# Attention and experts on eight cores: the last pair's output in two banks by query halves, the first stage rearranged, new orders on all engines

**Trace summary.** One profiled execution on the slowest core, in us unless ns is written; L12 is line 12 of the kernel. 1 busy time (PEld: TensorE's weight loads), 2 busy tenths in 40 slices (PEclk: granted clock), 3 DMA queues, 4 the chain that ended last, 5 costly groups with the idle time before them and its releaser, 6 DMA issues.

```text
span 190.5 us, 4143 instructions; the slowest of 8 cores (187.1 to 190.5 us)
## 1 busy us (share of the span) xinstructions
PE 179.3 (94%) x1481; PEld 138.8 (73%) x1481; DVE 135.8 (71%) x348; ACT 139.2 (73%) x305; POOL 115.6 (61%) x167
## 2 busy tenths in 40 slices
PE   6896899999989999999999999999999999988983
PEld 2574677876777778797897889878898767666761
DVE  3746999997757787786868769774494955765474
ACT  3555778976769988479897778898967978187640
POOL 8649608589988593302960786509960288889820
PEclk9997999999999999999999999999999999999999
DMA  5642999950001055122440513161222311110101
GB/s 142 135 169 67 382 178 286 214 186 28 14 28 45 28 165 158 67 75 94 120 160 0 151 59 97 31 191 29 83 64 105 107 36 43 45 28 15 31 14 55
DMA packets 9172, 18.69 MB, mean 98 GB/s; under 512 B 1728, under 2 KB 3680, under 8 KB 8896
## 3 DMA queue, kind: packets, MB, share of 16 engines
q1 hardware_dynamic: 7136, 14.93, 26.6%
q0 software_dynamic: 1296, 3.02, 5.5%
q10 hardware_dynamic: 720, 0.48, 0.8%
HBM read 11.87 MB, written 6.55 MB: 97 GB/s over the span
## 4 chain that ended last, share of the span: by engine, by line
PE 56%; POOL 22%; DVE 6%; issue 6%; DMA 5%; ACT 2%; SPq 1%; POOLq 0%; DVEq 0%; ACTq 0%
PE scores L683 13%; PE ring L694 12%; POOL probs L531 9%; PE o_ps L721 8%; POOL w_ring L562 6%; PE ring L790 6%; PE ring L803 5%; DMA w_raw<-wv 5%; POOL xs L546 3%; PE ring L777 3%; POOL probs L525 3%; DVE probs L1058 3%; PE scores L648 1%; PE scores L649 1%; PE scores L653 1%
## 5 line engine op out<-in xcount | busy, mean ns | idle before, releaser
L531 POOL TENSOR_SCALAR probs<-probs,row_inv 128x1024 f32<-128x1024 f32 (+3 forms) x64 | 49.1, 772 | 42.4 <-DVE row_inv L1063 40.6
L920 ACT ACTIVATE probs<-probs,neg_max 128x512 f32<-128x512 f32 (+3 forms) x64 | 52.4, 821 | 13.0 <-DVE neg_max L1058 13.0
L1058 DVE CUSTOM_DVE_ANT_0 probs<-scores,mask 128x256 f32<-128x256 f32 (+3 forms) x64 | 50.6, 820 | 15.0 <-PE scores L683 14.9
L694 PE MATMUL ring<-ident,probs 128*128 128x128 f32 x288 | 38.8, 276 | 1.6 <-POOL probs L531 1.3
L683 PE MATMUL scores<-k_parts,q_parts 64*128 64x512 f32 (+1 forms) x288 | 35.6, 377 | 3.6 <-DVE neg_max L1058 1.8
L694 PEld LDWEIGHTS ring<-ident,probs 128*128 128x128 f32 x288 | 32.0, 141 | 7.5 <-POOL probs L531 3.1
L721 PE MATMUL o_ps<-turned,v_all 128*64 128x256 f32 (+2 forms) x448 | 35.6, 308 | 0.0
L683 PEld LDWEIGHTS scores<-k_parts,q_parts 64*128 64x128 f32 x288 | 23.6, 187 | 12.2 <-DVE neg_max L1058 4.7
L721 PEld LDWEIGHTS o_ps<-turned,v_all 128*64 128x64 f32 x448 | 24.2, 137 | 11.2 <-issue 4.3
L1067 DVE COPY turned<-ring 128x512 f32<-128x512 f32 x37 | 24.9, 686 | 8.4 <-PE ring L694 7.9
L892 ACT ACTIVATE turned<-ring 128x512 f32<-128x512 f32 x35 | 19.7, 595 | 9.1 <-PE ring L694 9.0
(11 more groups left out here) (151 smaller groups left out, 272.9 us busy)
## 6 DMA issues: line engine op xcount, KB each, us to landing
w_ring<-w SPq DMA_DIRECT2D x7, 514.0 KB, 7.4
tokens<-xs SPq DMA_DIRECT2D x10, 256.0 KB, 3.5
xs<-w_ring SPq DMA_DIRECT2D x2, 1024.0 KB, 11.4
ys<-xn SPq DMA_DIRECT2D x7, 256.0 KB, 2.5
ys<-third_result SPq DMA_DIRECT2D x3, 256.0 KB, 4.2
xs<-w_ring SPq DMA_DIRECT2D x1, 640.0 KB, 14.7
w_raw<-wv SPq DMA_DIRECT2D x2, 256.0 KB, 9.8
w_raw<-wm SPq DMA_DIRECT2D x1, 512.0 KB, 5.9
```

What stands on the lines that cost most here:

```text
L531: nc.gpsimd.tensor_scalar(at, at, inv, 1.0, ALU.mult, ALU.mult).then_inc(scaled, 1)
L694: last = nc.tensor.transpose(bank(*key)[:, b * P:(b + 1) * P], tile, ident[:, :])
L920: nc.scalar.activation(at, at, ACT.Exp, bias=neg_max[:, pair % 2, i:i + 1], scale=-1.0, accum_out=row_sum[:, pair % 2, i:i + 1]).then_inc( ...
L1058: nc.vector.tensor_tensor_reduce(probs_of(s, h), score_bank(s, h), masks[s % 2][:, T - width:T], -1.0, -2 * NEG, ALU.add, ALU.min, neg_max ...
```

**Old kernel.**

| | before |
|---|---|
| median of 3 runs | 191.84 us (190.88 to 192.12) |
| profiled execution, its own time | 192.26 us |
| its span, slowest core | 190.5 us (cores 187.1 to 190.5) |
| TensorE busy | 179.3 us, 94% |
| VectorE, ScalarE, GpSimd busy | 135.8, 139.2, 115.6 us |
| mean granted clock, slowest core | 0.991 |

**Computes.**

```python
xn = layernorm(x)                                   # x: 4 x 1024 x 128, f32
# attention over the 1024 rows of a batch entry, 16 heads of 64, causal
q, k, v = (einsum('btc,chd->bhtd', xn, w) for w in (query_mat, key_mat, value_mat))
w = where(causal, einsum('bhtd,bhzd->bhtz', q, k) * 8, -inf)
o = einsum('bhtz,bhzd->bhtd', softmax(w), v)
attn = o.transpose(0, 2, 1, 3).reshape(4, 1024, 1024) @ linear_m1
# experts: one shared, 31 routed, each 128 -> 128 -> 128, top 3
aff = softmax(xn @ Wr + br); vals, idx = top_k(aff, 3)
ffn = gelu(xn @ ws1 + bs1) @ ws2 + bs2 + xn
ffn += sum over the chosen e of gate_e * (gelu(xn @ We1[e] + Be1[e]) @ We2[e] + Be2[e])
out = x + attn + ffn
```

**Change tried.** Three parts. In the last pair the output is summed in two banks, one for each half of the queries (second half in `o_ps`, first half in a bank of the scores), and copy, low part, projection, addition and output transfer go by halves; `ox` is the second half's projection, at the end of TensorE's list. In the first stage the moments of all eight tiles are made together, five tiles are normalised on VectorE, two on ScalarE and one on GpSimd (four, two and two before), ScalarE rounds the first weights ahead of the deviations, the masks are made before the low parts of x, the value weights and `other` are issued from ScalarE's queue, and TensorE's idle matmuls are 22 of 512 columns, with none between the turns of x. Last, all four lists of order are new: the same words in another order, except that `mk` is gone from VectorE's list, `ve12` went from ScalarE to VectorE, `e` and `xe`/`ye` words change between these two, and `ox.7` is added. How the lists begin and end now:

The rest of the diff, without the lists:

```diff
-        DVE_TILES, ACT_TILES, POOL_TILES = (0, 1, 4, 5), (2, 6), (3, 7)
+        DVE_TILES, ACT_TILES, POOL_TILES = (0, 1, 3, 4, 5), (2, 6), (7,)
...
+        LAST_PAIR = PAIRS - 1
+        OF_HALF = (slice(OWN // 2, OWN), slice(0, OWN // 2))
+        LAST_O = (o_ps, scores[0][:, 0:BANK])
+        OPENS, CLOSES = (0, 6), (8, 7)
+        assert all(PE_AT["a", n, LAST_PAIR] < PE_AT["a", 8, LAST_PAIR] for n in range(7)) and PE_PROGRAM[-1][0] == "ox"
+        assert PE_AT["a", 8, LAST_PAIR] < PE_AT["a", 7, LAST_PAIR]
...
-            for n in range(2, len(WEIGHT_PARTS)):
+            for n in range(4, len(WEIGHT_PARTS)):
...
-            sp.dma_start(out[:, 0:OWN // 2], acc[:, 0:OWN // 2]).then_inc(out_done, DMA)
+            sp.dma_start(out[:, OF_HALF[0]], acc[:, OF_HALF[0]]).then_inc(out_done, DMA)
...
             for c in range(2):
-                pool.wait_ge(rstd_made, c + 1)
-                for n in of_half(POOL_TILES, c):
-                    nc.gpsimd.tensor_scalar(xn[:, n, :], x_sb[:, n, :], moments[:, n, 0:1], rstd[:, n:n + 1],
-                                            ALU.subtract, ALU.mult).then_inc(normed[c], 1)
                 lower_weights(c)
+            pool.wait_ge(rstd_made, 1)
+            for n in POOL_TILES:
+                nc.gpsimd.tensor_scalar(xn[:, n, :], x_sb[:, n, :], moments[:, n, 0:1], rstd[:, n:n + 1],
+                                        ALU.subtract, ALU.mult).then_inc(normed[n // SLOTS], 1)
             for c in range(2):
...
-                    last = nc.tensor.matmul(o_ps[h * DK:(h + 1) * DK, to:to + count],
+                    half = int(to < OWN // 2)
+                    into = LAST_O[half] if pair == LAST_PAIR else o_ps
+                    if pair == LAST_PAIR:
+                        first, final = n == OPENS[half], n == CLOSES[half]
+                    last = nc.tensor.matmul(into[h * DK:(h + 1) * DK, to:to + count],
...
-                nc.tensor.matmul(bank(*key)[:, :], high, o_high[:, :], start=True, stop=False)
-                nc.tensor.matmul(bank(*key)[:, :], low, o_high[:, :], start=False, stop=False)
-                nc.tensor.matmul(bank(*key)[:, :], high, o_low[:, :], start=False, stop=True).then_inc(ring_full, 1)
+                cols = OF_HALF[0] if pair == LAST_PAIR else slice(0, OWN)
+                nc.tensor.matmul(bank(*key)[:, cols], high, o_high[:, cols], start=True, stop=False)
+                nc.tensor.matmul(bank(*key)[:, cols], low, o_high[:, cols], start=False, stop=False)
+                nc.tensor.matmul(bank(*key)[:, cols], high, o_low[:, cols], start=False, stop=True).then_inc(ring_full, 1)
+
+            def project_out_last(pair):
+                to, cols = scores[1], OF_HALF[1]
+                pe.wait_ge(o_lowered, pair + 2)
+                high, low = (w[:, pair * C:(pair + 1) * C] for w in (wm_high, wm_low))
+                nc.tensor.matmul(to[:, cols], high, o_high[:, cols], start=True, stop=False)
+                nc.tensor.matmul(to[:, cols], low, o_high[:, cols], start=False, stop=False)
+                nc.tensor.matmul(to[:, cols], high, o_low[:, cols], start=False, stop=True).then_inc(ring_full, 1)
...
-            keep_busy(14, BANK)
-            keep_busy(12, P)
+            keep_busy(22, BANK)
             pe.wait_ge(consts_made, 2)
-            turn_x(0)
-            keep_busy(4, P)
-            turn_x(1)
-            keep_busy(4, P)
+            for c in range(2):
...
             act.dma_start(x_sb[:, SLOTS:KT, :], x[:, SLOTS:KT, :]).then_inc(x_in[1], DMA)
+            act.dma_start(other[:, :], other_bias).then_inc(other_in, DMA)
             load_weights(act, 0)
+            for n in range(2, 4):
+                load_weights(act, n)
             act.wait_ge(wr_zero, 2)
             act.dma_start(br_rows[:, 0:E], br.rearrange("(a e) -> a e", a=1).to_broadcast([P, E])).then_inc(br_in, DMA)
-            act.dma_start(other[:, :], other_bias).then_inc(other_in, DMA)
...
             def copy_o(pair):
-                act.wait_ge(o_summed, pair + 1)
                 if pair > 0:
                     act.wait_ge(ring_full, full("o", 0, pair - 1))
+                if pair == LAST_PAIR:
+                    for n, cols in enumerate(OF_HALF):
+                        act.wait_ge(o_summed, pair + 1 + n)
+                        nc.scalar.activation(o_high[:, cols], LAST_O[n][:, cols], ACT.Copy).then_inc(o_copied, 1)
+                    return
+                act.wait_ge(o_summed, pair + 1)
                 nc.scalar.activation(o_high[:, :], o_ps[:, :], ACT.Copy).then_inc(o_copied, 1)
 
...
-            deviations(0)
-            round_weights(0)
-            normalise(0)
-            deviations(1)
-            round_weights(1)
+            for n in range(2):
+                round_weights(n)
             act.wait_ge(wr_in, DMA)
             nc.scalar.activation(wr_high[:, :], wr_raw[:, :], ACT.Copy).then_inc(wr_rounded, 1)
-            normalise(1)
+            deviations()
+            normalise()
             high_x(0)
...
-                for half in range(2):
-                    cols = slice(half * OWN // 2, (half + 1) * OWN // 2)
-                    nc.vector.tensor_tensor(acc[:, cols], acc[:, cols], bank(*key)[:, cols], ALU.add).then_inc(result_made, 1)
+                for half, cols in enumerate(OF_HALF):
+                    made = bank(*key)
+                    if half == 1:
+                        dve.wait_ge(ring_full, len(USES) + 1)
+                        made = scores[1]
+                    nc.vector.tensor_tensor(acc[:, cols], acc[:, cols], made[:, cols], ALU.add).then_inc(result_made, 1)
 
             def low_o(pair):
+                if pair == LAST_PAIR:
+                    for n, cols in enumerate(OF_HALF):
+                        dve.wait_ge(o_copied, pair + 1 + n)
+                        nc.vector.tensor_tensor(o_low[:, cols], LAST_O[n][:, cols], o_high[:, cols].bitcast(F32), ALU.subtract).then_inc(o_lowered, 1)
+                    return
                 dve.wait_ge(o_copied, pair + 1)
                 nc.vector.tensor_tensor(o_low[:, :], o_ps[:, :], o_high[:, :].bitcast(F32), ALU.subtract).then_inc(o_lowered, 1)
 
...
+            for c in range(2):
+                statistics(c)
+            variances()
+            inverse_deviations()
+            normalise()
+            make_masks()
+            dve.wait_ge(wr_rounded, 1)
+            nc.vector.tensor_tensor(wr_low[:, :], wr_raw[:, :], wr_high[:, :].bitcast(F32), ALU.subtract).then_inc(wr_split, 1)
+            low_x(0)
+            low_x(1)
```

More of the change, by code:

```diff
@@ L40 @@
-POOL_ORDER = """ow lv3 lv2 rw4 lv4 rw5 lv5 z31.0 z30.0 z20.0 z21.0 z11.0 z10.0 st0 st1 z0.0 z1.0 st2 wl st3 rs st4 z30.1 z31.1 st5 z21.1 z20.1 st6 st7 z10.1 z11.1 st8 st9 z0.1 z1.1 st10 st11 z30.2 z31.2 z21.2 z20.2 z11.2 z10.2 z1.2 z0.2 z31.3 z30.3 z20.3 z21.3 z10.3 z11.3 gd0 z1.3 z0.3 gd1 gd2 z30.4 z31.4 z20.4 z21.4 gd3 gd4 z10.4 z11.4 gd5 z1.4 gd6 z0.4 z30.5 gd7 z31.5 z21.5 z20.5 gd8 z10.5 z11.5 gd9 z0.5 z1.5 gd10 z31.6 z30.6 z21.6 gb0 z20.6 gb1 gb2 z10.6 z11.6 gb3 gb4 gb5 z1.6 z0.6 gb6 gb7 z30.7 gb8 z31.7 z20.7 z21.7 gb9 z11.7 z10.7 gb10 gb11 z0.7 z1.7"""
+PE_ORDER = """ka.0 q.0 kb.0 lg s3.0 v12 v11 v13 v0 v6 v1 s2.0 v15 v9 v7 s1.0 v10 v14 v8 rk v3 s0.0 ov v4 v5 v2 t2.0 kb.1 t0.0 ka.1 t8.0 t3.0 q.1 a0.0 a3.0 a2.0 t4.0 t5.0 t1.0 s3.1 a5.0 gt a4.0 a1.0 s2.1 t6.0 t7.0 xt0 a6.0 s1.1 s0.1 a7.0 a8.0 kb.2 ka.2 q.2 t1.1 t5.1 t0.1 t3.1 t2.1 t4.1 up0 t8.1 s3.2 a0.1 a5.1 a3.1 a1.1 a4.1 s2.2 t7.1 t6.1 dn0 s0.2 s1.2 a6.1 a2.1 o.0 q.3 xt1 xt2 t2.2 ka.3 t0.2 up1 t1.2 kb.3 t4.2 a7.1 a8.1 t5.2 t3.2 up2 xt3 t8.2 s3.3 t6.2 up3 dn1 a0.2 a1.2 s2.3 t7.2 dn2 o.1 s0.3 s1.3 a2.2 a4.2 a3.2 a6.2 a7.2 a5.2 a8.2 xt4 q.4 t4.3 t1.3 t5.3 ka.4 kb.4 t8.3 t0.3 up4 t3.3 t2.3 s3.4 a0.3 a4.3 a1.3 t7.3 dn3 s2.4 t6.3 dn4 o.2 xt5 s0.4 s1.4 a5.3 a6.3 a2.3 a3.3 a7.3 a8.3 xt6 xt7 ka.5 t3.4 t0.4 q.5 t1.4 t2.4 kb.5 t5.4 t8.4 up5 t4.4 s3.5 up6 dn5 up7 s2.5 t6.4 xt8 t7.4 a0.4 a3.4 a6.4 a1.4 a4.4 a2.4 s1.5 s0.5 xt9 dn6 kb.6 xt10 q.6 o.3 up8 dn7 a7.4 a5.4 a8.4 t0.5 t5.5 t2.5 ka.6 xt11 t4.5 t8.5 dn8 t1.5 up9 t3.5 up10 s3.6 t6.5 up11 dn9 dn10 dn11 o.4 s2.6 a0.5 a6.5 a4.5 a2.5 t7.5 s0.6 s1.6 a1.5 a3.5 a7.5 a5.5 kb.7 a8.5 ka.7 t1.6 t2.6 q.7 t3.6 t5.6 t0.6 t4.6 t8.6 s3.7 o.5 a0.6 a2.6 s2.7 t6.6 t7.6 a5.6 a1.6 a4.6 a6.6 a3.6 s1.7 s0.7 a7.6 a8.6 t3.7 t0.7 t1.7 t2.7 t5.7 o.6 a0.7 a5.7 a1.7 a3.7 t4.7 a2.7 t6.7 t7.7 t8.7 a4.7 a6.7 a8.7 a7.7 tc o.7 ox.7"""
@@ new lines @@
```

(83 more changed lines are left out.)

3 lines of the change are left out of this document (removed).

**Forecast.** TensorE was taken to set the pace almost everywhere, busy for 94% of the span, with only its gaps to be won. First stage, end and middle summed as 191.84 - 1.0 - 0.7 - 0.2 = 189.9 us, range 187.8 to 192.0 us.

**Effect.** Change in run time: +0.50%.

| | before | changed |
|---|---|---|
| median of 20 runs | 192.05 us | 192.67 us |
| ratio to before, 95% interval | | 1.0050 (1.0027 to 1.0072) |
| profiled execution, its own time | 192.26 us | 192.17 us |
| its span, slowest core | 190.5 us | 190.4 us |
| spans of the eight cores | 187.1 to 190.5 us | 189.1 to 190.4 us |

A ratio leaves out executions that are over 1.5% above the fastest of the same kernel, so it can differ from that of two medians.

The account below looks back on a forecast made before the run.

Parts of the forecast that it names:

- first stage: Before the first scores: TensorE's 1.57 us gap mostly closed and the clock kept; up to 1.7 us back, counted 1.0 us.
- end: After the last products: by halves, first copy overlaps them and the rest of the chain is about half as long; 0.7 us less.
- middle: Between first stage and end: TensorE has hardly a gap, so the new orders give 0 to 0.5 us, counted 0.2 us.
- caution on the combination of the experts' results: At the end: VectorE's 3.49 us combination ends just before the low part; its gathers must come earlier for the full 0.7 us.
- strongest way to the other side: First stage: roundings ahead of the deviation wait, or value weights land later; scores 1.5 us later, clock low, 193 us.

**Why the prediction was wrong.**

The prediction subtracted three gains, first stage 1.0 us, end 0.7 us, middle 0.2 us, and came to 189.9 us, 1.0% faster, with a range up to 192.0 us. The kernel became 0.5% slower, 192.67 us against 192.05 us in the same comparison. The main cause: the gain at the end is real (0.7%), and the other two parts, the new first stage and the new orders, which were counted as gains, cost about 1.2% together; either of them alone takes back the whole gain (ratio 1.0064 with the first stage, 1.0009 with the orders). With the last pair's output by halves and nothing else changed, the kernel took 190.60 us, ratio 0.9928 (0.9898 to 0.9958, from four executions; a fifth took 193.8 us); with everything it is 1.0050 (1.0027 to 1.0072).

- **End: right in kind and nearly in size.** Splitting the last output in halves was counted at 0.7 us. With the halves alone, the time from the end of the last products to the end of the last addition fell from 3.24 to 2.35 us on the slowest core, and to 2.33 to 2.41 us on seven of the eight cores of the changed kernel. The caution on the combination of the experts' results held as well: on the eighth, the slowest, its gathers landed late, it ended 0.44 us after the last products, and only 0.5 us was saved.
- **First stage: the failed step is "I expect the scores to start about when they did, the gap before them mostly closed and the clock kept ... I count 1.0 us".** The gap did close. But the scores did not start when they did, and the clock was not kept: it fell on four of eight cores, as before. With the lists of before, the new first stage and the halves made the kernel 0.6% slower, 1.4% slower than the halves alone; with the new lists, the new first stage cost 0.4% (1.0050 against 1.0009), with intervals that overlap. What took its place: ScalarE rounds the key weights ahead of the deviation, and waits for them up to 2.84 us, on each core as their transfer happens to land. The slowest core of the changed kernel started its first scores at 17.30 us, the slowest of before at 15.95. There TensorE waited 1.98 us for its first tiles, in place of 0.55 us in all on the slowest core of before, and the clock fell over the projections (granted 0.72 from 10 to 15 us) in place of over the scores. The prediction had named this wait as its strongest way to the other side, at 193 us; it left it out of its sum, and its range ended at 192.0 us. It had read rows of one core, the slowest, where eight cores decide, and this holds for the gain too: the gap of 1.57 us before the first scores stood on that core and, with 1.42 us, on one other. The second slowest core ended only 0.4 us earlier, at 190.1 us, with no gap there and with a fallen clock, so closing the gap alone could not give 1.0 us.
- **How much of it is that wait is open.** With the deviation put ahead of the rounding in the changed kernel, all first scores started by 15.7 us and the ratio went from 1.0050 to 1.0022 (0.9996 to 1.0048). With the lists of before, the same edit took it from 1.0064 to 0.9976 (0.9928 to 1.0024). Both go the same way, but each pair of intervals still overlaps, and the second pair is also not of like executions: the first of its ratios holds four of seven that had a second fall of the clock (see below), the other one of six.
- **The second fall.** With the new first stage and the lists of before, 7 of 10 executions took 193.7 us or more, and still 5 of 11 took 193.5 to 194.7 us with the deviation first; in all twelve a core had a mean clock of 0.982 or less. In the two of them that were profiled, one core's clock fell over the projections; behind that, two of VectorE's products in the routing lay beside subtractions of GpSimd and took 1.84 to 1.88 and 1.56 us, where they take 0.54 and 0.30 us on a core without a fall; TensorE then waited 1.85 and 1.84 us for the second scores; and the clock fell again, to 0.50 from 26 to 28 us. Of the 20 executions of the changed kernel, 19 have no core under 0.987, and one took 215.0 us, so this cost of the first stage is not a part of the measured 0.5%. Why the first fall comes, and on which core, stays open.
- **Middle and lists: the failed step is "TensorE has hardly a gap there, so the new orders give 0 to 0.5 us".** It looked at TensorE's gaps alone, while the new lists acted at 15 to 25 us through VectorE. With the old first stage, the new lists cost 0.8% (1.0009 against 0.9928, intervals apart); with the new first stage they cost nothing that shows (1.0050 against 1.0064). GpSimd's new order has three subtractions in a row, 5.50 us, without the copies that stood between them. VectorE's affinities, 0.29 us alone, take 1.3 to 2.0 us beside them on all eight cores; before, that happened in full on three of eight (2.15 to 2.26 us) and in part on one. The second scores then start 7.9 us after the first on a core without a fall of the clock, 5.3 us before, of which 0.7 us is one more value product. With the first seven words of GpSimd's old order put back in the changed kernel, the affinities took 0.56 to 0.57 us on the two cores without a fall, and these ended at 187.4 and 187.9 us in place of 189.1 to 189.8: this shows the hold's price on a core. The kernel was no faster (192.7 to 194.3 us, and once 213.9 us): its slowest core had its key weights rounded only at 9.35 us, and its clock fell. So the hold's price in the time of the kernel was not measured by itself. The later hold of the row numbers' conversion (1.65 to 1.67 us in place of 0.17 on all eight cores) and other differences of the lists were not taken apart.
- **Why so little shows in the end.** In the kernel before, the slowest core was already one with a held product and a fallen clock. The new order brings the hold to every core, which lifts the fast cores by 2 us and the slowest hardly. This, and the second fall that the new lists do not show, can explain why the lists and the first stage together cost less (1.2%) than the sum of their parts (2.2%); it was not tested by itself.

**What to carry to other kernels.**

On a program whose time is that of the slowest of eight cores, read the landing of each transfer on all cores, and put no wait for a transfer ahead of work that does not need it. When an order is rearranged, look not only at the engine that sets the pace, but at which GpSimd operations now lie beside VectorE's products from two SBUF operands and its conversions: a 0.3 us product can take as long as the GpSimd operation beside it, and delaying that one only moves the hold to the next such instruction. A change of several parts is best timed part by part: here a gain of 0.7% was hidden in a loss. And look at single executions before comparing medians: a cost that falls on one core in some executions only, as the second fall of the clock here, puts a kernel's times in two groups.

**What the runs showed of the hardware that was not expected.**

- Conversions on VectorE are held as well: one of 32 columns took 1.86 us beside GpSimd's subtraction, 0.18 us otherwise, and one of 12 columns 1.66 us in place of 0.17. The maxima, which read scores from PSUM, took the same 1.22 us beside either.
- The clock does not follow the wait alone. With the new first stage and the old lists, one core waited 2.34 us for its tiles and its clock fell, another waited 2.18 us and its did not. In the changed kernel the clock of core 2 was at 0.66 from 15 to 20 us, though TensorE was busy for all 5 us:

```profile
15.00:20.00 5.00, 5.00 (x23) 0.66 0.17 37
```

- The 64 KB of key weights took 3.6 to 5.0 us from issue to landing on the eight cores before. With a small transfer ahead of them and the value weights behind them on ScalarE's queue they took 4.2 to 6.2 us (core 5, the slowest, by its issues: KB each, us to landing). What does it was not tried.

```profile
w_raw<-wk ACTq DMA_DIRECT2D x1, 64.0 KB, 6.2
```
